# A two-layer cross-attention kernel: the second layer's keys are projected behind the first layer's projections, and their two transfers are issued by Pool instead of SP

## The chip, the cores and the metric

One Trainium2 chip, 8 cores. Every core does the same work for one of the 8 items of the batch and never talks to the others. The metric is the device time of the slowest core in microseconds; before the change it is 330.31 us, the median of three runs (329.68, 330.31, 334.85).

## The reference, cut to what matters

```python
# layer 0: x (256 rows) attends to ctx (1601 rows) and to itself; 16 heads of 16
h = concat([ctx, x]); q = x @ q_w + q_b; k, v = split(h @ kv_w + kv_b)
a = softmax(mask(q @ k.T / 16)) @ v
a = rmsnorm(a @ out_w + out_b + x) * postnorm_w
x = gelu(a @ mlp_w1 + mlp_b1) @ mlp_w2 + mlp_b2 + x
# layer 1: the new x attends to the same ctx; 32 query heads of 8, 8 key heads
q = x @ Wq + bq; k = ctx @ Wk + bk; v = ctx @ Wv + bv
a = softmax(q @ k.T / sqrt(8) + mask) @ v
x = layernorm(a @ Wo + bo + x) * gamma + beta
```

Only q of the second layer depends on the first layer. Its k and v are projections of ctx, which is an input.

## The kernel before

The short path (it is the one that runs; a general one stands behind it for other masks) is a list of small steps, `ORDER`, worked out when the kernel is built. Every engine goes through the same list and issues its own share of each step; semaphores tie the shares together. So the order of steps on each engine is the order of the list, and a step that waits holds everything behind it on its engine.

`order()` is a planner: it has lanes of steps, `parts` gives each step's engines and durations, `needs` gives what must have ended and how much later it may start, and the weights `FAVOUR`, `AHEAD` and `LEAD` decide among steps that are ready. PSUM results go through a ring of five banks (six later), and a step that takes a bank waits for the reader of the step that held it.

The stages on the time axis:

- *Projections* (0 to 25 us): q0 and k0 of the first layer, two blocks of 128 columns each (o = 0, 1), then v0 for six blocks of keys, then v1 0. q and k are needed in three bfloat16 pieces whose sum is the float32 value. ScalarE writes the value and piece 0 (L2236, L2237), VectorE the two rests (L2321 to L2325). SP stores the pieces to a scratch tensor in memory and loads them back in another layout, so that the six products of pieces lie along the partitions (`store_q0`, `store_k0`, `load0`). The last of these loads count up `first_in`.
- *First layer* (34 to 95 us): eight jobs (two blocks of queries, four groups of heads). For each: eight `scan` steps (scores, and their maximum on VectorE), `max`, `turn` (the maximum is turned on TensorE, L2090, copied by ScalarE, and SP writes it as two small rows into the queries, L1922), six `fill` steps (scores again, now less the maximum, L2102; exp on ScalarE), `product` with the values (L2126), `read`, `den`, `spread`, `proj`. `fill n 0` waits until the rows of `turn n` are in. Behind its two rows a turn also issues a large load on SP: turns 0 and 1 the halves of the mask (L1927), 2 and 3 the halves of w_1q (L1929), 4 and 5 those of w_2.
- *Bridge* (95 to 147 us): for each half h of the rows `row`, `square`, `mean`, `invert`, `up`, `cube`, `tanh`, `down`, `q1`: the norm, the MLP and the second layer's q. `q1` is split into three pieces; SP stores them in six transfers (`store_q1`, L1956) and loads them back in two (`load_q1`, L1964). The load needs `clear_q`, Pool's memset of the queries' tile, which lies on the memory of the context and so waits for the last v1 step.
- In the bridge, before the change, stand `k1 0` and `k1 1` (L2043: the keys of the second layer, 16 matmuls of 401 columns, halves of the context side by side), `store_k1` (L1936: two transfers) and `load_k1` (L1943: three transfers), and `v1 1` to `v1 3` (L2053, 0.5 to 2 us each on TensorE).
- *Second layer* (137 us to the end): ten jobs of 13 or 26 scans and as many fills and products. `scan 8 0`, its first step, waits for the queries of half 0 and for the keys (L2074 to L2076).

On SP the order around the change is: ..., `store_k1`, `load_k1`, `store_q1 0`, `load_q1 0`, `flag`, ..., `store_q1 1`, `turn 8`, `load_q1 1`. On Pool, behind its memsets at the start (the last is that of keys1, L1847, which ends at 29.42 us), only `clear_w`, the additions behind `down` and `clear_q` are left.

Of the kernel before, what the change touches and what calls it, by code (L numbers as in the profile page):

```python
# [16 lines left out]
HALVES = H // P  # L17
# [10 lines left out]
RUNS = ((0, 3), (3, 2), (5, 1))  # L28
# [42 lines left out]
L1 = Layer(8, 8, SC, 512)  # L71
HEADS0, HEADS1 = 4 * L0.NG, 4 * L1.NG
KV1 = L1.NG * L1.D
C1 = -(-SC // 4)
# [13 lines left out]
V1_STEPS = -(-L1.NKB // V1_KBS)  # L88
# [18 lines left out]
def parts(step):  # L107

    kind, a = step[0], step[1:]
    columns = lambda n: n / 2400  # L110
    if kind in SPLITS:
        n = {"k0": L0.KEYS // 2, "q0": SQ, "k1": C1}[kind]
# [18 lines left out]
    if kind == "proj":  # L131
# [6 lines left out]
            "clear_q": [("pool", 3.6)], "clear_w": [("pool", 2.0)], "load_w": [("sp", 2.0)], "store_k1": [("sp", 1.3)], "load_k1": [("sp", 1.5)], "store_q1": [("sp", 2.9)], "load_q1": [("sp", 1.3)]}[kind]  # L138


def needs(step):

    kind, a = step[0], step[1:]
    if kind in ("scan", "max", "turn", "fill", "product", "read", "den", "spread", "proj"):
        n = a[0]
# [19 lines left out]
        if kind == "spread":  # L165
            return [(("den", n), 0)]
        return [(("spread", n), 0)] + ([] if first else [(("load_w",), 3.0)]) + ([(("row", qb - 1), 0) for qb in job.qbs if qb] if first else [(("residual", QB - 1 if n >= N0 + HALVED else 0), 0)])
    h = a[0] if a else 0
# [4 lines left out]
            "k1": [(("turn", 0), 0)], "v1": [(("k0", HALVES - 1, 1), 0)], "store_k1": [(("k1", 1), 0)], "load_k1": [(("store_k1",), 2.7)], "clear_q": [(("k1", 1), 0), (("v1", V1_STEPS - 1), 0)], "store_q1": [(("q1", h), -1.2)], "load_q1": [(("store_q1", h), 2.0), (("clear_q",), 0)],  # L173
# [80 lines left out]
AHEAD = {"scan": 1.03, "fill": 1.31}  # L254
FAVOUR = {"row": 11.68, "square": -2.12, "mean": 4.64, "invert": 13.23, "up": 2.73, "cube": -10.38, "tanh": 12.39, "down": 4.09, "q1": -7.18, "max": 15.59, "turn": 0.24, "read": 7.0, "den": 0.08, "spread": 0.09, "proj": -0.02, "scan": 0.04, "product": -0.0, "v0": -0.9, "v1": -1.68, "k1": -1.38, "residual": -0.61, "see": -0.33, "judge": -4.04, "flag": -5.35, "invert0": 0.22, "tanh0": -0.19, "q10": -0.01, "mean0": 3.68, "row0": -2.68, "square0": 4.26, "square1": -1.01, "down1": -0.15, "tanh1": 13.35, "store_k1": -3.24, "store_q1": -1.43, "down0": -0.87, "up1": -5.23, "invert1": 1.81, "cube0": 10.2, "q11": -0.13, "load_k1": 0.18, "mean1": 8.34, "cube1": 26.99, "load_q1": -3.0, "row1": 7.79, "up0": -0.71}
# [1414 lines left out]
def short_path(nc, t, scratch, out, flag_stored, flag_dram, general):  # L1670

    with ExitStack() as ctx:
# [134 lines left out]
        with nc.Block() as block:  # L1807
            @block.gpsimd
            def _(pool):
# [59 lines left out]
            def _(sp):  # L1869
# [14 lines left out]
                for step in ORDER:  # L1884
# [51 lines left out]
                    if kind == "store_k1":  # L1936
                        last = SPLIT_NO["k1", 1] + 1
                        sp.wait_ge(split_step, 3 * last)
                        sp.wait_ge(split_read, 2 * last)
                        for half in range(2):  # L1940
                            sp.dma_start(scratch["kp1"][:, :, 2 * C1 * half:2 * C1 * (half + 1)].rearrange("c g k -> g c k"),
                                         pc_k1[64 * half:64 * half + 64].rearrange("g c i k -> g c (i k)")).then_inc(k1_stored, 16)
                    if kind == "load_k1":  # L1943
                        sp.wait_ge(k1_stored, 32)
                        sp.wait_ge(made, MADE["keys1"])
                        for c0, n in RUNS:
                            sp.dma_start(keys1[L1.D * c0:L1.D * (c0 + n)],
                                         scratch["kp1"][0:n].rearrange("c (d g) k -> (c d) g k", g=L1.NG)).then_inc(k1_in, 16)
# [599 lines left out]
```

## Time and profile before

| | us |
|---|---|
| median of the runs | 330.31 |
| the profiled execution | 330.91 |
| its span on the slowest core (core 5) | 329.2 |
| spans of the cores | 321.2 to 329.2 |
| busy: TensorE / VectorE / ScalarE / Pool | 267.3 / 221.1 / 168.7 / 34.9 |

The lines of the page that cut the span into 40 slices of 8.2 us, where a digit is the busy share in tenths and PEclk is the granted clock of TensorE:

```profile
PE   7881619999898920395999999999999999999960
...
PEclk9798757999999995587999999999999999999996
DMA  7989693332001494304100000000000000000001
```

TensorE is busy nearly all of the time from slice 6 on (49 us), with one hole in slices 14 to 16 (115 to 140 us), where the DMA engines are busy and PEclk falls to 5. The span begins at the first instruction; the 1.7 us between it and the execution's own time lie outside it.

### The profile page before, as it was taken

The numbers are of one execution on the slowest core, as the hardware profiler recorded it, in microseconds if no ns is written. First come the engines' busy times: TensorE is split into PE (matmuls) and PEld (weight loads), VectorE is DVE, ScalarE is ACT, GpSimd is POOL, SyncE is SP. The second block draws the span as 40 slices with busy tenths as digits, with TensorE's granted clock in tenths as the row PEclk, the third lists the DMA queues.
The fourth block names the chain that finished last, engine by engine and source line by source line (L and its number), as shares of the span: only waits on it lengthen the run. The fifth ranks groups of instructions, "written<-read, shape, count | busy, mean of one in ns | idle before, by whom it ended". The sixth has DMA issues, their size and how long they took to land.

```text
span 329.2 us, 6723 instructions; the slowest of 8 cores (321.2 to 329.2 us)
## 1 busy us (share of the span) xinstructions
PE 267.3 (81%) x2611; PEld 150.2 (46%) x2611; DVE 221.1 (67%) x471; ACT 168.7 (51%) x337; POOL 34.9 (11%) x36
## 2 busy tenths in 40 slices
PE   7881619999898920395999999999999999999960
PEld 2560206777696910271454455434434444344440
DVE  6790826888258560269989999989997988921131
ACT  1510006786946040001578653776686676889830
POOL 8895000000020230010000000000000000000000
PEclk9798757999999995587999999999999999999996
DMA  7989693332001494304100000000000000000001
GB/s 170 258 179 187 128 191 105 94 135 66 4 16 18 106 106 62 50 1 83 16 2 1 2 2 2 1 2 2 2 0 2 3 0 2 0 2 3 0 4 39
DMA packets 15423, 16.87 MB, mean 51 GB/s; under 512 B 7767, under 2 KB 13800, under 8 KB 15144
## 3 DMA queue, kind: packets, MB, share of 16 engines
q1 hardware_dynamic: 15384, 16.37, 23.4%
q8 instruction: 23, 0.38, 0.5%
q14 instruction: 16, 0.13, 0.1%
HBM read 12.76 MB, written 3.53 MB: 49 GB/s over the span
## 4 chain that ended last, share of the span: by engine, by line
PE 67%; DMA 15%; DVE 6%; SPq 4%; issue 2%; ACT 2%; DVEq 0%; ACTq 0%
PE s_psum L2126 20%; PE s_psum L2082 16%; PE s_psum L2105 13%; DMA s_kp<-s_pc_k 6%; DVE s_m_parts L2349 4%; PE s_psum L2102 3%; DMA s_qp<-s_pc_q 3%; PE s_psum L2191 3%; DMA s_queries<-s_m_turned 2%; PE s_psum L2162 2%; DMA s_hT<-in_ctxT 2%; PE s_psum L2142 2%; SPq L1956 2%; DMA s_queries<-s_qp 1%; PE s_psum L2033 1%
## 5 line engine op out<-in xcount | busy, mean ns | idle before, releaser
L2349 DVE TENSOR_REDUCE s_m_parts<-s_psum 128x1 f32<-128x512 f32 (+3 forms) x272 | 155.4, 628 | 43.9 <-PE s_psum L2082 43.1
L2258 ACT ACTIVATE s_probs<-s_psum 128x512 f32<-128x512 f32 (+1 forms) x256 | 135.6, 599 | 53.7 <-PE s_psum L2105 42.8
L2082 PE MATMUL s_psum<-s_keys,s_queries 128*128 128x512 bf16 (+2 forms) x320 | 91.8, 346 | 36.0 <-DMA s_queries<-s_qp 20.5
L2126 PE MATMUL s_psum<-s_probs,s_values 128*32 128x128 f32 (+3 forms) x1424 | 74.2, 327 | 1.4 <-ACT s_probs L2258 1.0
L2105 PE MATMUL s_psum<-s_queries,s_keys 128*128 128x512 bf16 (+1 forms) x208 | 68.6, 382 | 0.3 <-DMA s_queries<-s_m_turned 0.3
L2082 PEld LDWEIGHTS s_psum<-s_keys,s_queries 128*128 128x128 bf16 x320 | 26.1, 100 | 73.9 <-DMA s_queries<-s_qp 21.1
L2126 PEld LDWEIGHTS s_psum<-s_probs,s_values 128*32 128x32 f32 (+1 forms) x1424 | 35.6, 109 | 33.0 <-ACT s_probs L2258 14.4
L2105 PEld LDWEIGHTS s_psum<-s_queries,s_keys 128*128 128x128 bf16 (+1 forms) x208 | 19.5, 100 | 20.5 <-issue 2.1
L2246 ACT CAST s_m_turned<-s_psum 8x128 bf16<-8x128 f32 (+1 forms) x18 | 4.4, 244 | 35.8 <-PE s_psum L2090 35.7
L2370 DVE RECIPROCAL s_inverse<-s_psum 128x4 f32<-128x4 f32 (+1 forms) x18 | 3.3, 183 | 28.6 <-PE s_psum L2135 28.5
L2102 PE MATMUL s_psum<-s_queries,s_keys 128*128 128x128 bf16 (+1 forms) x192 | 18.4, 227 | 1.6 <-DMA s_queries<-s_m_turned 1.4
L2102 PEld LDWEIGHTS s_psum<-s_queries,s_keys 128*128 128x128 bf16 (+1 forms) x192 | 13.5, 104 | 6.3 <-DMA s_queries<-s_m_turned 1.6
L2290 ACT ACTIVATE s_qf<-s_psum,s_b_q 128x128 f32<-128x128 f32 x4 | 1.3, 367 | 28.1 <-PE s_psum L2200 28.1
L2379 DVE TENSOR_TENSOR s_attended<-s_psum,s_out_T 128x128 f32<-128x128 f32 (+1 forms) x18 | 5.9, 330 | 6.9 <-PE s_psum L2142 6.9
L2033 PE MATMUL s_psum<-s_hT,s_w_qk 128*128 128x256 f32 (+2 forms) x24 | 8.7, 522 | 1.9 <-DMA s_hT<-in_ctxT 1.1
L2142 PE MATMUL s_psum<-s_ident,s_inverse_wide 128*128 128x128 f32 x48 | 9.0, 290 | 0.9 <-DVE s_inverse_wide L2373 0.9
L2191 PEld LDWEIGHTS s_psum<-s_hidden,s_w 128*128 128x128 f32 x64 | 9.3, 227 | 0.5 <-issue 0.3
L2191 PE MATMUL s_psum<-s_hidden,s_w 128*128 128x128 f32 x64 | 9.3, 311 | 0.0
L2162 PE MATMUL s_psum<-s_w_o,s_attended 128*128 128x256 f32 x32 | 8.9, 389 | 0.5 <-DVE s_attended L2379 0.5
L2264 ACT COPY s_out_T<-s_psum 128x128 f32<-128x128 f32 (+1 forms) x18 | 5.6, 309 | 7.1 <-PE s_psum L2126 6.8
L2142 PEld LDWEIGHTS s_psum<-s_ident,s_inverse_wide 128*128 128x128 f32 x48 | 7.2, 190 | 3.5 <-DVE s_inverse_wide L2373 1.8
L1860 POOL MEMSET s_w_o<- 128x2048 f32 x1 | 1.8, 1804 | 65.3 <-PE s_psum L2126 65.3
(113 smaller groups left out, 221.3 us busy)
## 6 DMA issues: line engine op xcount, KB each, us to landing
s_mask<-in_mask SPq DMA_DIRECT2D x2, 800.5 KB, 7.2
s_w_1q<-in_w_1q SPq DMA_DIRECT2D x2, 640.0 KB, 5.4
s_hT<-in_ctxT SPq DMA_DIRECT2D x1, 1152.0 KB, 12.3
s_keys<-s_kp SPq DMA_DIRECT2D x2, 528.8 KB, 6.1
s_w<-in_w SPq DMA_DIRECT2D x2, 512.0 KB, 5.0
s_queries<-s_qp SPq DMA_DIRECT2D x2, 384.0 KB, 7.8
s_queries<-s_qp SPq DMA_DIRECT2D x4, 192.0 KB, 4.5
s_keys<-s_kp SPq DMA_DIRECT2D x2, 352.5 KB, 7.2
```

What stands on the lines that cost most here:

```text
L1956: sp.dma_start(scratch["qp1"][o, c0:c0 + n, :, c].rearrange("c p q -> p c q"), pc_q1[:, o, piece_no:piece_no + 1, c].to_broadcast([P, n, P ...
L2033: last = mm(ps[:, 0:n], w_qk0[:, i, w0:w0 + P], hT[:, i, c0:c0 + n], start=(i == 0), stop=(i == HALVES - 1))
L2082: last = mm(ps[:, i * w:(i + 1) * w], q, k, start=True, stop=True)
L2102: last = mm(ps[0:r, j * P:(j + 1) * P], keys0[:, head, k0:k0 + r], queries0[:, head, job.q], start=True, stop=True)
L2105: last = mm(ps[0:r].rearrange("p (h q) -> p h q", q=job.NQ), keys1[:, job.G, k0:k0 + r], queries1[:, head:head + job.UNIT_HEADS, job.q], s ...
L2126: last = mm(out_ps[32 * j:32 * j + 32, 0:job.NQ], v, p, start=(kb == 0), stop=(kb == job.layer.NKB - 1))
L2142: last = mm(ps[:, qb * P:(qb + 1) * P], inverse_wide[:, n % 2, 4 * qb:4 * qb + 4].rearrange("p j r -> p (j r)"), ident[:], start=True, sto ...
L2162: last = mm(sum1_ps[:, qb * H:(qb + 1) * H], attended[:, n % 2, i * P:(i + 1) * P], w_o1[:, job.G], start=False, stop=(job.G == L1.NG - 1) ...
L2191: last = mm(ps[:, 0:P], w_2[:, f, o * P:(o + 1) * P], hidden[:, f * P:(f + 1) * P], start=(f == 0), stop=(f == NF - 1))
L2258: nc.scalar.activation(probs[0:r, unit % NPROB], bank(step)[0:r], ACT.Exp).then_inc(probs_ready, 1)
L2349: dve.tensor_reduce(largest, bank(step)[:, 0:len(heads) * w].rearrange("p (j k) -> p j k", k=w), AX.X, ALU.max)\
L2379: dve.tensor_tensor(attended[:, n % 2, c], bank(step)[:, c], out_T[:, n % 2, c], ALU.mult).then_inc(multiplied, 1)
```

## The change

`k1 0` and `k1 1` no longer need `turn 0` but the last k0 step; the planner puts them, and `store_k1`, right behind the v0 steps and ahead of `v1 0`. The code that issues the transfers of `store_k1` and `load_k1` is taken out of SP's program and put into Pool's, with one wait added to the store: it waits until the second block of the first layer's queries and keys has been loaded (`first_in[1]`). The planner's costs for the two steps are Pool's now, and `load_k1` is due 24 us behind the store in its reckoning. v1 1 to v1 3 stay in the bridge; in the new order v1 1 and v1 2 stand ahead of `down 0 0`, and v1 3 behind `q1 0`, as before. The weights are new, which exchanges some neighbouring steps.

```diff
-            ... "store_k1": [("sp", 1.3)], "load_k1": [("sp", 1.5)], ...
+            ... "store_k1": [("pool", 2.0)], "load_k1": [("pool", 3.0)], ...
-            "k1": [(("turn", 0), 0)], ... "load_k1": [(("store_k1",), 2.7)], ...
+            "k1": [(("k0", HALVES - 1, 1), 0)], ... "load_k1": [(("store_k1",), 24.0)], ...
-AHEAD = {"scan": 1.03, "fill": 1.31}
-FAVOUR = {"row": 11.68, "square": -2.12, ...}
+AHEAD = {"scan": 1.03, "fill": 0.96}
+FAVOUR = {"row": 8.41, "square": -2.27, ...}
@@ in Pool's program
+                    if kind == "store_k1":
+                        last = SPLIT_NO["k1", 1] + 1
+                        pool.wait_ge(split_step, 3 * last)
+                        pool.wait_ge(split_read, 2 * last)
+                        pool.wait_ge(first_in[HALVES - 1], 16 * 4)
+                        for half in range(2):
+                            pool.dma_start(scratch["kp1"][:, :, 2 * C1 * half:2 * C1 * (half + 1)].rearrange("c g k -> g c k"),
+                                         pc_k1[64 * half:64 * half + 64].rearrange("g c i k -> g c (i k)")).then_inc(k1_stored, 16)
+                    if kind == "load_k1":
+                        pool.wait_ge(k1_stored, 32)
+                        for c0, n in RUNS:
+                            pool.dma_start(keys1[L1.D * c0:L1.D * (c0 + n)],
+                                         scratch["kp1"][0:n].rearrange("c (d g) k -> (c d) g k", g=L1.NG)).then_inc(k1_in, 16)
@@ in SP's program
-                    if kind == "store_k1":
-                        ... (the same two transfers, without the wait for first_in)
-                    if kind == "load_k1":
-                        ... (the same three transfers, with a wait for Pool's memset of keys1)
```

## Rows read from the trace of the kernel before

**Rows 1.** Waits, longest first (who waits <- for whom: us in total, times, longest).
```profile
PE s_psum L2082 <- DMA s_queries<-s_qp: 20.5, 1, 20.5
```

**Rows 2.** Chain of waits (start us, us, what).
```profile
121.22 10.61 DMA s_qp<-s_pc_q
```

**Rows 3.** Timeline of the SP queue (start us, us, engine line op out<-in xcount).
```profile
57.94 0.47 SPq L1929 DMA_DIRECT2D s_w_1q<-in_w_1q  x1
...
62.19 1.19 SPq L1922 DMA_DIRECT2D s_queries<-s_m_turned  x2
...
107.16 1.35 SPq L1941 DMA_DIRECT2D s_kp<-s_pc_k  x2
...
112.66 1.24 SPq L1947 DMA_DIRECT2D s_keys<-s_kp  x3
...
113.94 7.69 SPq L1956 DMA_DIRECT2D s_qp<-s_pc_q  x6
...
131.89 1.30 SPq L1964 DMA_DIRECT2D s_queries<-s_qp  x2
...
147.42 2.93 SPq L1956 DMA_DIRECT2D s_qp<-s_pc_q  x6
...
153.42 1.28 SPq L1964 DMA_DIRECT2D s_queries<-s_qp  x2
```

**Rows 4.** Busy time by stretch (PE, PEld, DVE, ACT, POOL; PEclk, DMA share, GB/s).
```profile
147.40:152.00 4.60, 1.30 (x8) 0.52 (x7) 4.40 (x12) 0.26 (x1) 0.00 (x0) 1.00 0.38 86
...
152.00:153.40 1.40, 1.39 (x6) 0.32 (x4) 1.40 (x3) 0.00 (x0) 0.00 (x0) 0.77 0.00 1
```

**Rows 5.** Timeline of PE, around the second stop.
```profile
100.70 2.92 PE L2050 MATMUL s_psum<-s_hT,s_w_v 128*64 128x401 f32 x16
...
111.18 1.11 PE L2200 MATMUL s_psum<-s_x,s_w_1q 128*128 128x128 f32 x8
...
137.34 1.46 PE L2082 MATMUL s_psum<-s_keys,s_queries 128*128 128x512 bf16 x3 [20.46 <-DMA s_queries<-s_qp]
```

**Rows 6.** Timeline of DVE, from the end of the first layer on.
```profile
103.43 0.58 DVE L2321 TENSOR_TENSOR s_rest<-s_xf,s_pc_k 128x401 f32<-128x401 f32 x1
...
104.94 0.69 DVE L2431 SCALAR_TENSOR_TENSOR s_hidden<-s_cubic,s_up 128x512 f32<-128x512 f32 x1
...
112.99 0.29 DVE L2442 CAST s_pc_q<-s_qf 128x256 bf16<-128x256 f32 x1 [1.18 <-ACT s_qf L2290]
...
116.40 2.17 DVE L2422 TENSOR_SCALAR s_cubic<-s_cubic 128x512 f32<-128x512 f32 x1 [0.70 <-ACT s_cubic L2281]
```

**Rows 7.** Timeline of POOL, same stretch.
```profile
114.78 3.51 POOL L1856 MEMSET s_queries<- 128x4096 f32 x1 [4.14 <-issue]
```

**Rows 8.** Busy time by stretch; PEclk where the clock falls and returns.
```profile
122.00:123.00 1.00, 0.00 (x0) 0.00 (x0) 0.97 (x2) 0.00 (x0) 0.00 (x0) 0.52 0.93 111
...
142.00:143.00 1.00, 1.00 (x6) 0.57 (x4) 0.61 (x2) 0.00 (x0) 0.36 (x1) 0.74 0.00 0
```

**Rows 9.** Timeline of PE before and in the first layer.
```profile
23.70 1.89 PE L2060 MATMUL s_psum<-s_w_v,s_hT 128*128 128x64 f32 x16
...
33.80 3.58 PE L2082 MATMUL s_psum<-s_keys,s_queries 128*128 128x353 bf16 x11 [8.21 <-DMA s_keys<-s_kp]
...
46.85 0.77 PE L2082 MATMUL s_psum<-s_keys,s_queries 128*128 128x353 bf16 x2 [6.51 <-DMA s_keys<-s_kp]
...
65.54 0.61 PE L2102 MATMUL s_psum<-s_queries,s_keys 128*65 128x128 bf16 x8
```

**Rows 10.** Busy time by stretch; DMA share in the first layer and behind the keys' load.
```profile
53.00:63.00 10.00, 9.73 (x153) 7.19 (x152) 8.73 (x25) 7.42 (x17) 0.00 (x0) 0.96 0.30 102
...
112.60:121.20 8.60, 4.28 (x39) 4.05 (x38) 6.34 (x10) 2.90 (x5) 3.51 (x1) 1.00 0.83 99
...
121.20:131.90 10.70, 0.00 (x0) 0.00 (x0) 1.95 (x5) 1.26 (x2) 0.00 (x0) 0.54 0.53 73
```

**Rows 11.** The page, part 6 (issue xcount, KB each, us to landing).
```profile
s_w_1q<-in_w_1q SPq DMA_DIRECT2D x2, 640.0 KB, 5.4
```

More of the change, by code:

```diff
@@ L137, in parts @@
             "residual": [("pe", columns(8 * P))], "see": [("act", 1.5)], "judge": [("dve", 0.5)], "flag": [("pe", 0.1), ("dve", 0.1)],
-            "clear_q": [("pool", 3.6)], "clear_w": [("pool", 2.0)], "load_w": [("sp", 2.0)], "store_k1": [("sp", 1.3)], "load_k1": [("sp", 1.5)], "store_q1": [("sp", 2.9)], "load_q1": [("sp", 1.3)]}[kind]
+            "clear_q": [("pool", 3.6)], "clear_w": [("pool", 2.0)], "load_w": [("sp", 2.0)], "store_k1": [("pool", 2.0)], "load_k1": [("pool", 3.0)], "store_q1": [("sp", 2.9)], "load_q1": [("sp", 1.3)]}[kind]
 def needs(step):
@@ L172, in needs @@
             "see": [(("turn", 1), 6.0)], "judge": [(("see", QB - 1), 0)], "flag": [(("judge",), 0)],
-            "k1": [(("turn", 0), 0)], "v1": [(("k0", HALVES - 1, 1), 0)], "store_k1": [(("k1", 1), 0)], "load_k1": [(("store_k1",), 2.7)], "clear_q": [(("k1", 1), 0), (("v1", V1_STEPS - 1), 0)], "store_q1": [(("q1", h), -1.2)], "load_q1": [(("store_q1", h), 2.0), (("clear_q",), 0)],
+            "k1": [(("k0", HALVES - 1, 1), 0)], "v1": [(("k0", HALVES - 1, 1), 0)], "store_k1": [(("k1", 1), 0)], "load_k1": [(("store_k1",), 24.0)], "clear_q": [(("k1", 1), 0), (("v1", V1_STEPS - 1), 0)], "store_q1": [(("q1", h), -1.2)], "load_q1": [(("store_q1", h), 2.0), (("clear_q",), 0)],
             "clear_w": [(("product", N0 - 1, L0.NKB - 1), 0)], "load_w": [(("clear_w",), 0)]}.get(kind, [])
@@ L253 @@
 FILLS = 4
-AHEAD = {"scan": 1.03, "fill": 1.31}
-FAVOUR = {"row": 11.68, "square": -2.12, "mean": 4.64, "invert": 13.23, "up": 2.73, "cube": -10.38, "tanh": 12.39, "down": 4.09, "q1": -7.18, "max": 15.59, "turn": 0.24, "read": 7.0, "den": 0.08, "spread": 0.09, "proj": -0.02, "scan": 0.04, "product": -0.0, "v0": -0.9, "v1": -1.68, "k1": -1.38, "residual": -0.61, "see": -0.33, "judge": -4.04, "flag": -5.35, "invert0": 0.22, "tanh0": -0.19, "q10": -0.01, "mean0": 3.68, "row0": -2.68, "square0": 4.26, "square1": -1.01, "down1": -0.15, "tanh1": 13.35, "store_k1": -3.24, "store_q1": -1.43, "down0": -0.87, "up1": -5.23, "invert1": 1.81, "cube0": 10.2, "q11": -0.13, "load_k1": 0.18, "mean1": 8.34, "cube1": 26.99, "load_q1": -3.0, "row1": 7.79, "up0": -0.71}
+AHEAD = {"scan": 1.03, "fill": 0.96}
+FAVOUR = {"row": 8.41, "square": -2.27, "mean": 4.9, "invert": 15.2, "up": -0.2, "cube": -11.3, "tanh": 10.22, "down": 8.57, "q1": -8.42, "max": 11.09, "turn": 0.25, "read": 10.68, "den": 0.09, "spread": 0.09, "proj": -0.02, "scan": 0.04, "product": -0.01, "v0": -0.43, "v1": -1.68, "k1": -1.42, "residual": -0.63, "see": -0.18, "judge": -4.14, "flag": -4.53, "invert0": -0.44, "tanh0": -0.96, "q10": 0.23, "mean0": 3.42, "row0": -1.57, "square0": 4.05, "square1": -3.27, "down1": -0.15, "tanh1": 11.94, "store_k1": 1.72, "store_q1": 2.28, "down0": -0.67, "up1": -5.8, "invert1": 1.91, "cube0": 13.48, "q11": -0.28, "load_k1": -2.77, "mean1": 4.03, "cube1": 31.24, "load_q1": -3.98, "row1": 7.78, "up0": -0.71}
 PRODUCTS = [("product", n, kb) for n, job in enumerate(JOBS) for kb in range(job.layer.NKB)]
@@ L1935, in _ @@
                         sp.dma_start(flag_dram, flag[:]).then_inc(flag_stored, 16)
-                    if kind == "store_k1":
[L1937 to L1942, printed above, removed]
-                    if kind == "load_k1":
[L1944 to L1948, printed above, removed]
                     if kind == "store_q1":
```

## The prediction

> **What bounds the kernel now.** I read the waits first. The largest stop of TensorE is at line 2082: 20.5 us in one piece, behind the transfer of the second layer's queries [rows 1]. The change touches what lies around it, so I followed the chain of waits back from it: a single store of query pieces took 10.61 us to land [rows 2]. The SP timeline says why. The twelve query stores come in two groups of six, one per half of the rows. The first group is issued from 113.94 us on, right behind the store of the key pieces (107.16) and the load of the keys (112.66), 0.62 and 1.23 MB by their shapes (3 and 6 times 64 x 1604 numbers of 2 bytes) on the same queue; the load that waits for all six can only be issued at 131.89. The second group is issued at 147.42 with nothing ahead of it, and its load goes at 153.42 [rows 3]. So the same six stores took 17.95 us behind the keys and at most 6.0 us alone; alone they were probably done sooner, as the DMA engines were busy for 0.38 of 147.4 to 152 and for 0.00 of 152 to 153.4 [rows 4]. The stop is mostly a queue in front of the queries, not the queries themselves.
>
> **Step 1, the two projections leave the bridge between the layers.** k1 0 and k1 1 take TensorE 2.92 us from 100.70 on, and they sit ahead of the step q1 0, which ends at 112.29 [rows 5]. Their splits hold VectorE too: three instructions from 103.43 for the first, after which the second half of hidden can only start at 104.94 [rows 6]. Without them hidden is ready about 1.5 us sooner (104.94 less 103.43), and so are the down products behind it. In the new order v1 2 stands ahead of the down products instead of between them and q1 0, so its time no longer counts there either, but q1 0 then waits some 0.5 us for VectorE's result of the last product (an estimate; the row of a comparable VectorE piece is the 0.29 us cast). The bounds are 1.5 us (only hidden) and 2.9 us (all of the projection). I take 2.3 us.
>
> **Step 2, the SP queue is free when the query pieces are ready.** From the end of q1 0 on TensorE (112.29) to the first store it is 1.65 us [rows 3, 5]; the store came right at the end of the keys' load issue, though VectorE's first piece at 112.99 plus 0.29 was there at 113.3 [rows 6]. Free, the store goes at 113.3: 0.65 us gained.
>
> **Step 3, the query stores have no keys ahead of them.** 17.95 us become those of the second group: at least 4.6 (the end of the stretch that shows traffic) and at most 6.0 us. I take 5.3, as the landing has to be reported after the last traffic. Gain 12.65 us (11.95 to 13.35). The load behind them, 131.89 to TensorE's restart at 137.34 [rows 5], keeps its 5.45 us.
>
> Steps 1 to 3 give 2.3 + 0.65 + 12.65 = 15.6 us, and TensorE restarts at 121.7 us. What is late next? Pool's clearing of queries1, 3.51 us from 114.78 [rows 7]. It waits for the last v1 step, which moves with q1 0, so it would end at 118.29 less 2.3 = 116.0. The query stores land at 113.3 less 2.3 plus 5.3 = 116.3. The two are level; if the clearing did not move at all, 2.0 us of the gain would go. VectorE's half of the MLP for the second rows runs beside the stop as before; its 2.17 us for one tensor_scalar in the middle of Pool's clearing [rows 6, 7] moves along with it. After the restart the same scans follow in the same order up to the second store_q1, so I pass the 15.6 us on to the end whole: behind the stop TensorE is one long busy line, and nothing there waits for a fixed time.
>
> **The clock.** The granted clock was at its upper level (2.4 GHz) until 122 us and at the lower one (1.2 GHz; 0.52 in the first microsecond) from 122 on, TensorE having stood since 116.9; it came back within 142 to 143 (0.74), 5 us after work had restarted [rows 8]. The new stop runs from about 114.6 to 121.7, 7.1 us, and TensorE had stood for 5.1 us when it fell here. So I take it to fall again, with the same slow start behind it: 0. If the clock stays up, the 5.2 us of work between restart and return run in half, 2.6 us less.
>
> **Step 4, what the projections cost in their new place.** They go behind v0 and ahead of v1 0. There TensorE works until 25.6 (23.70 plus 1.89) and then stands 8.21 us, until 33.80, for the first keys; a further 6.51 us pass before 46.85 [rows 9]. 2.92 us fit into the first stop alone. VectorE's two splits, 1.5 us each, end at the latest some 5.2 us behind the matmuls (3.0, and 2.2 if a cast stretches beside one of Pool's memsets as the tensor_scalar above did): 23.70 + 2.92 + 5.2 = 31.8, still ahead of 33.80. Price 0; if this cover were gone, the 6.51 us behind it would absorb them, hence no bound above 0 either.
>
> **Step 5, the transfers in their new place.** Pool issues the store once the first layer's loads have landed, which is when scan 2 0 starts, 46.85, and the load as soon as the store is back, however late the order writes it, since Pool has nothing between them. The moved issues are two stores and three loads; SP loses them (1.35 and 1.24 us of issue, [rows 3]). From 53 to 63 Pool does nothing [rows 10], and what stands behind the transfers in its program is the clearing of w_o1, after the first layer's last product, and of queries1 [rows 7], so their issue costs nothing there. The bytes do. They now meet the masks, w_1q and w_2 and, above all, the small rows of each turn, which fill n waits for. How much engine time they want: behind the keys' load the engines were busy for 0.83 of 8.6 us and 0.53 of 10.7, 12.8 us, of which the six stores alone would be some 1.8 (0.38 of 4.6); so the load takes some 11 us of all engines [rows 4, 10]. From 53 to 63 they are free for 0.70, 7 us in ten: the load fits, but it fills the stretch until past 65. The half of w_1q issued at 57.94 takes 5.4 us to land; turn 3's rows are issued behind it at 62.19, and fill 3 0 (the second four of the eight matmuls at 65.54) runs near 65.8 [rows 3, 9, 11]. That is 3.6 us of margin. Below: 0, all in the free shares. Above: if the other queue doubles w_1q's 5.4 us, turn 3's rows can start only at 68.7 and, with about 1 us for themselves, are 4 us late; the same once more for the mask ahead of turn 2 makes 8 us. I take 2.5 us, nearer to 0, because the load has the free shares first and only one of the two overlaps needs to be bad to come to 4.
>
> **Step 6, the changed weights of the order.** A few fills, products and dens change places with neighbours, with the same instructions. 0, between -1 and +1.5 us.
>
> One rule speaks against Pool as the issuer. First the row: a VectorE tensor_scalar of 128x512 took 2.17 us while Pool's memset ran [rows 6, 7]. The Trainium skill, "SBUF — State Buffer", section "SBUF: two separate sides", says that GpSimd writes the descriptors of its own DMAs and is shut out of a port pair while VectorE runs an instruction in a 2-port mode. That the two block each other this trace agrees with (2.17 us); no run here shows a DMA from Pool. By that rule only the keys would come later, and the sum would stay as it is until they come later than the queries (rival F).
>
> **The sum** against this execution's own 330.9 us: -15.6 + 2.5 = -13.1, so 317.8. The median of the runs shown is 330.3, 0.6 below; that gives 317.2, and I say 317.5, as step 6 leans up.
>
> **Rivals.**
> *A, the forecast*: 317.5, its own range 315 to 320.5. Chance 0.60.
> *B, the first layer pays*: the rows of turns 2 and 3 come 4 us late each. For it: they share a queue with the halves of the mask and of w_1q [rows 11]. Against: engines busy for 0.30 only. 330.3 - 15.6 + 8 = 322.7. Chance 0.17. "DMA: Bandwidth & Descriptors", section "Queues, rings and completion order", has each DMA engine go round its queues packet by packet; by that rule SP's transfers are at worst halved in speed while Pool's last, which is this case and not D.
> *C, the stop stays*: the 17.95 us are the stores' own and only steps 1 and 2 count: 330.3 - 3 + 2.5 = 329.8. Against: the second group [rows 3]. Chance 0.06.
> *D, slower*: in the first layer the rows of turns 1 to 3 are held by the key transfers as the query stores were, 12.65 us each, less the 3.6 us of margin, 9.05: 27.2 - 15.6 = +11.6, 341.9. It needs Pool's queue to hold a row of SP's as a transfer ahead on the same queue does, and no row shows that. It makes the kernel slower from a hold of 8.8 us per turn on (3 x 5.2 = 15.6). Chance 0.03.
> *E, better*: step 5 costs nothing (330.3 - 15.6 = 314.7), or the clock stays up besides (312.1). Chance 0.12.
> *F, Pool's transfers are so slow that the keys, not the queries, come last*: they have from 46.9 to 121.7, 75 us, where SP needed 107.16 to 131.89 at most for all. With keys 8 us late it gives 317.5 + 8 = 325.5. Chance 0.02.
>
> **How the numbers follow.** A change of 2% is 6.6 us, about what a measurement of this kernel can tell from none; faster means below 323.7. A, E and most of B lie there: 0.60 + 0.12 + 0.12 = 0.84. The rest of B, C and F: 0.05 + 0.06 + 0.02 = 0.13. D: 0.03. The range goes from 313, which takes in most of E, to 324, which takes in most of B; what it leaves out is C, D, F and their edges.
>
> **What would show it.** In the changed profile: the wait of line 2082 for the queries falls from 20.5 to about 7 us; the first query store is issued near 111, its load near 116.4, TensorE restarts near 121.7; k1's matmuls stand near 24 us and the next wait for keys shrinks by about 3; the clock still falls once in the stop; Pool's queue carries 1.85 MB between 47 and 70; between 47 and 100 the first layer is 1 to 4 us longer. The prediction is wrong if the queries' load is issued later than 119, or if fills of the first layer wait for the turned rows for more than 5 us in all.

## The result, and the profile after

The kernel with the change takes 335.0 us (median of 20 runs), the kernel before 330.4 us in the runs taken beside it. Half of the 20 runs, the profiled one among them, were in a slower state, mostly with cores of one die at a lower granted clock, and the ratio leaves such runs out on both sides: it is 1.0074, with a 95% interval of 1.0041 to 1.0106, a little slower, or 332.8 us beside the 330.4. The forecast was 317.5 us, in a range of 313 to 324. The first profile (slowest core 5, span 337.5 us) gives the lines down to the clock; stretches are compared on a second profile of the same kernel, called e0_after, whose slowest core (core 1) has a span of 336.2 us.

The page of the changed kernel, the span in 40 slices of 8.4 us:

```profile
PE   5984619509998997395999999999999999999940
...
PEclk9797555956999999587899999999999999999965
DMA  6888698962120102304100000000000000000001
...
q0 software_dynamic: 272, 1.85, 4.1%
...
s_w_1q<-in_w_1q SPq DMA_DIRECT2D x2, 640.0 KB, 10.1
```

The last line is of the page's part 6: a half of w_1q now takes 10.1 us to land, for 5.4 before [rows 11]. Pool's queue (q0) carries the 1.85 MB. Counted from 0, the hole of TensorE that stood in slices 14 to 16 before is now one slice, the 16th, at 3 tenths. A new hole stands in the 7th and 8th (59 to 76 us), with TensorE at 5 and 0 tenths, and the granted clock is at 5 in the 8th.

The waits of TensorE in the changed kernel, first profile, core 5 (who waits <- for whom: us in total, times, longest):

```profile
PE s_psum L2102 <- DMA s_queries<-s_m_turned: 13.1, 2, 11.7
PE s_psum L2082 <- DMA s_keys<-s_kp: 12.5, 2, 6.5
PE s_psum L2082 <- DMA s_queries<-s_qp: 7.6, 1, 7.6
```

The wait for the second layer's queries is 7.6 us where it was 20.5 [rows 1]. The first line is the new stop: line 2102 is a `fill` of the first layer, and it waits for the two small rows that hold the turned maximum. Before the change the slowest core waited 1.4 us there:

```profile
PE s_psum L2102 <- DMA s_queries<-s_m_turned: 1.4, 1, 1.4
```

The timeline of TensorE, SP and Pool on the same core shows what surrounds it (start us, us, engine line op, then in brackets the idle time before and what ended it):

```profile
24.48 2.92 PE L2050 MATMUL s_psum<-s_hT,s_w_v 128*64 128x401 f32 x16
...
35.83 3.73 PE L2082 MATMUL s_psum<-s_keys,s_queries 128*128 128x353 bf16 x11 [6.50 <-DMA s_keys<-s_kp]
...
75.53 0.61 PE L2102 MATMUL s_psum<-s_queries,s_keys 128*128 128x128 bf16 x4 [11.67 <-DMA s_queries<-s_m_turned]
...
59.39 1.19 SPq L1935 DMA_DIRECT2D s_queries<-s_m_turned  x2
60.63 0.46 SPq L1942 DMA_DIRECT2D s_w_1q<-in_w_1q  x1
...
76.95 1.19 SPq L1935 DMA_DIRECT2D s_queries<-s_m_turned  x2
...
129.27 2.94 SPq L1956 DMA_DIRECT2D s_qp<-s_pc_q  x6
...
134.88 1.29 SPq L1964 DMA_DIRECT2D s_queries<-s_qp  x2
...
49.22 1.51 POOL L1857 DMA_DIRECT2D s_kp<-s_pc_k  x2 [20.01 <-DMA s_keys<-s_kp]
...
57.67 1.55 POOL L1862 DMA_DIRECT2D s_keys<-s_kp  x3 [6.95 <-DMA s_kp<-s_pc_k]
```

Pool issues the three loads of the keys at 57.67; SP issues the rows of turn 2 at 59.39, behind them by 1.7 us. The rows are 2 KB in all. `fill 2 0` starts at 75.53, 16.1 us later. In e0_after, core 1, it is the same: rows issued at 59.37, `fill 2 0` at 75.66 after 11.8 us of waiting. Everything else in these lines is as meant: the projections at 24.48, the query stores and their load 5.61 us apart (129.27 to 134.88) where it was 17.95 [rows 3].

The clock fell in this new stop too. In e0_after, core 1, by stretch (us; busy time and count of PE, PEld, DVE, ACT, POOL; PEclk, DMA share, GB/s):

```profile
68.00:72.00 4.00, 0.00 (x0) 0.00 (x0) 0.00 (x0) 0.00 (x0) 0.00 (x0) 0.50 0.67 79
...
75.70:80.00 4.30, 4.30 (x42) 3.36 (x46) 1.63 (x4) 2.82 (x5) 0.00 (x0) 0.50 0.21 40
80.00:82.00 2.00, 2.00 (x28) 1.44 (x20) 0.70 (x3) 0.90 (x3) 0.00 (x0) 0.69 0.75 294
82.00:86.00 4.00, 4.00 (x60) 2.78 (x60) 3.39 (x11) 3.51 (x9) 0.00 (x0) 1.00 0.03 6
```

The granted clock is 0.50 (the 1.2 GHz level) from 68 us on, and work that starts again at 75.7 runs at that level until within 80 to 82. So the stop costs its own length and some 5 us of work at half speed behind it. Over the whole first layer the clock was at that level for 19.8 us at the median of the cores in e0_after, and for 6.9 us before the change.

**The balance by stretch.** Each column is the median over the eight cores, in us. "First layer" goes from TensorE's second start after the first layer's keys (46.85 in [rows 9]) to the clearing of w_o1 on Pool, which waits for the last product of that layer. "To the store" ends at the first query store, "to the load" at the load of the queries, "to the restart" at `scan 8 0`, "rest" at the end of the span.

| kernel | start | first layer | to the store | to the load | to the restart | rest |
|---|---|---|---|---|---|---|
| before | 46.0 | 47.6 | 18.6 | 16.4 | 5.7 | 191.9 |
| e0_after | 47.1 | 61.7 | 16.8 | 5.0 | 5.7 | 193.7 |

The gain is there: 1.8 us to the store and 11.4 us behind it, 13.2 in all. The first layer takes back 14.1, and the rest of the kernel another 1.8. These sum to 2.7 us, and 0.7% of 330.4 is 2.4. The starts differ by a microsecond, but they spread over 38 to 52 us between cores and runs of any of these kernels.

What the DMA engines did in the new stop is in the trace's record of single packets. Here they are for e0_after, core 1, by size and by the time at which they stood on their engines:

| packets | of | bytes | first start | last end | mean us of one |
|---|---|---|---|---|---|
| mask, half (its last 114 of 128) | 114 | 6404 | 55.7 | 59.0 | 0.28 |
| key load | 28 | 25,664 | 60.0 | 67.7 | 3.6 |
| w_1q, half | 128 | 5120 | 64.5 | 76.5 | 0.47 |
| key load | 12 | 25,664 | 67.2 | 70.8 | 2.9 |
| rows of turn 2 | 4 | 256 | 69.9 | 70.7 | 0.08 |
| key load | 8 | 25,664 | 70.0 | 74.1 | 3.4 |
| rows of turn 2 | 4 | 256 | 73.3 | 74.1 | 0.08 |

The key load is 48 packets of 25,664 bytes, one for each partition row it writes (24, 16 and 8), and each holds its engine for about 3.3 us, where a packet of the mask takes 0.28. The rows of turn 2 were issued from 59.4 on, and their eight packets get through at 69.9 to 70.7 and at 73.3 to 74.1, right where a wave of key packets ends. The next rows on that core, issued at 77.08 with no key packet about, pass at 78.3 to 79.0. The trace doesn't name the engine of a packet, but the times read like chains: 16 key packets start at 60.0 to 61.1, and each later one starts within 0.1 us of the end of an earlier one (12, then 12, then 8), apart from the rows, which slip in between. So the rows came through behind the third and the fourth large packet of a chain, though by the 1.2 us that the next rows needed they could have been there during the first. In the kernel before, the same load on SP's queue had the same 28, 12 and 8 packets from 114.4 to 129.4, with the query stores' small packets between and behind them. The obstacle of the bridge has been moved into the first layer, with what it did to others.

### The profile page after: what moved, and what is told of

It is laid out like the page before. It is cut to its first block, busy times and chain, and to the rows that moved or that the text cites. A ratio compares the mean times of both kernels' runs of the same rounds, so it can differ in the third digit from the quotient of the medians.

```text
span 337.5 us, 6722 instructions; the slowest of 8 cores (321.4 to 337.5 us)
## 1 busy us (share of the span) xinstructions
PE 276.6 (82%) x2611; PEld 153.8 (46%) x2611; DVE 222.8 (66%) x471; ACT 170.4 (50%) x337; POOL 37.7 (11%) x41
## 3 DMA queue, kind: packets, MB, share of 16 engines
q0 software_dynamic: 272, 1.85, 4.1%
## 4 chain that ended last, share of the span: by engine, by line
PE 68%; DMA 16%; DVE 7%; issue 3%; SPq 2%; ACT 2%; DVEq 0%
PE s_psum L2126 20%; PE s_psum L2082 16%; PE s_psum L2105 14%; DMA s_queries<-s_m_turned 7%; PE s_psum L2102 4%; DMA s_kp<-s_pc_k 3%; PE s_psum L2191 3%; PE s_psum L2162 2%; DMA s_hT<-in_ctxT 2%; DVE s_m_parts L2349 2%; PE s_psum L2142 2%; DMA s_queries<-s_qp 2%; PE s_psum L2135 1%; PE s_psum L2158 1%; DVE s_pc_k L2323 1%
## 5 line engine op out<-in xcount | busy, mean ns | idle before, releaser
L2082 PE MATMUL s_psum<-s_keys,s_queries 128*128 128x512 bf16 (+2 forms) x320 | 95.8, 354 | 20.3 <-DMA s_keys<-s_kp 12.5
L2126 PE MATMUL s_psum<-s_probs,s_values 128*32 128x128 f32 (+3 forms) x1424 | 76.2, 333 | 0.8 <-ACT s_probs L2258 0.8
L2105 PE MATMUL s_psum<-s_queries,s_keys 128*128 128x512 bf16 (+1 forms) x208 | 71.0, 386 | 0.6 <-DMA s_queries<-s_m_turned 0.5
L2082 PEld LDWEIGHTS s_psum<-s_keys,s_queries 128*128 128x128 bf16 x320 | 27.2, 102 | 59.5 <-DVE s_m_parts L2349 16.4
L2102 PE MATMUL s_psum<-s_queries,s_keys 128*128 128x128 bf16 (+1 forms) x192 | 19.7, 237 | 13.1 <-DMA s_queries<-s_m_turned 13.1
L2105 PEld LDWEIGHTS s_psum<-s_queries,s_keys 128*128 128x128 bf16 (+1 forms) x208 | 19.5, 101 | 19.8 <-ACT s_probs L2258 3.2
L2102 PEld LDWEIGHTS s_psum<-s_queries,s_keys 128*128 128x128 bf16 (+1 forms) x192 | 14.4, 110 | 18.0 <-DMA s_queries<-s_m_turned 13.6
L2379 DVE TENSOR_TENSOR s_attended<-s_psum,s_out_T 128x128 f32<-128x128 f32 (+1 forms) x18 | 6.0, 331 | 10.4 <-PE s_psum L2142 10.4
L2162 PE MATMUL s_psum<-s_w_o,s_attended 128*128 128x256 f32 x32 | 9.7, 419 | 0.5 <-DVE s_attended L2379 0.5
L2135 PEld LDWEIGHTS s_psum<-s_pick,s_out_T 128*128 128x128 f32 x48 | 7.4, 196 | 2.6 <-ACT s_out_T L2264 1.5
L2236 ACT ACTIVATE s_xf<-s_psum,s_columns 128x353 f32<-128x353 f32 (+2 forms) x6 | 3.4, 570 | 10.0 <-PE s_psum L2050 7.6
## 6 DMA issues: line engine op xcount, KB each, us to landing
s_w_1q<-in_w_1q SPq DMA_DIRECT2D x2, 640.0 KB, 10.1
```

The lines of the kernel that those rows point to most:

```text
L2082: last = mm(ps[:, i * w:(i + 1) * w], q, k, start=True, stop=True)
L2102: last = mm(ps[0:r, j * P:(j + 1) * P], keys0[:, head, k0:k0 + r], queries0[:, head, job.q], start=True, stop=True)
L2105: last = mm(ps[0:r].rearrange("p (h q) -> p h q", q=job.NQ), keys1[:, job.G, k0:k0 + r], queries1[:, head:head + job.UNIT_HEADS, job.q], s ...
L2126: last = mm(out_ps[32 * j:32 * j + 32, 0:job.NQ], v, p, start=(kb == 0), stop=(kb == job.layer.NKB - 1))
L2135: last = mm(ps[:, 4 * qb:4 * qb + 4], out_T[:, n % 2, qb * P:(qb + 1) * P], pick[JOBS[n].layer][:], start=True, stop=True)
L2162: last = mm(sum1_ps[:, qb * H:(qb + 1) * H], attended[:, n % 2, i * P:(i + 1) * P], w_o1[:, job.G], start=False, stop=(job.G == L1.NG - 1) ...
```

## The experiments

The theory after these traces, called H below: the packets of the key load hold the rows of turn 2, whoever issues them, so what counts is when they run. Its rivals: the rows suffer from the queue that they share with w_1q; or the slow part is Pool as an issuer; or the changed order makes the loss. Ratios are to the kernel before on the same chip, with 95% intervals.

**e0_after: the same kernel again, with a second profile.** No edit.

> The changed kernel itself, for a profile to set beside the others. Theory P (large packets): Pool's load of the second layer's keys goes out as 48 packets of 25,664 bytes, about 3.3 us each (median in the trace's packet records), three on some engines, and the two small rows of turn 2 wait until they are through. Then one wait of TensorE at fill 2 0 (line 2102) for the turned rows of 10 to 14 us, the wait for the second layer's queries at 7 to 8 us, time 330 to 336. Rival B (bytes): what holds the rows is the sum of bytes on the engines, not the size of packets; for this run it expects the same.

Measured: 337.17 us, ratio 1.0136 (1.0009 to 1.0264). The wait at `fill 2 0` is 9.3 to 11.8 us on the eight cores; the table above is from it.

**e1_no_load: the three loads of the keys left out.** The second layer then scores against keys that were never loaded.

```diff
-                    if kind == "load_k1":
-                        pool.wait_ge(k1_stored, 32)
-                        for c0, n in RUNS:
-                            pool.dma_start(keys1[...], scratch["kp1"][...]).then_inc(k1_in, 16)
...
-                                pe.wait_ge(k1_in, 16 * len(RUNS))
```

> The three transfers of load_k1 are left out, and the wait for them at scan 8 0; the second layer then reads keys of constant value, so the output is not the reference's. Store and projections stay early. P and B both expect the wait at fill 2 0 to go back to under 2 us and the time to about 315 to 318 (330.3 less the 12.9 us that the wait for the queries lost, less about 2 for the projections). A third theory, O (the new order or the early projections cost the time, or the store does), expects 322 or more and a wait or a longer first layer that stays.

Measured: 322.1 us, ratio 0.9685 (0.9605 to 0.9765). The wait in the first layer is gone (1.0 us at the median of the cores, for 11.5 with the load), and the first layer takes 48.9 us. So the stores alone, still early on Pool, don't hold the rows. But the time is 4 us above the 318 that was expected: the first layer is still 1.3 us longer than before, the rest of the kernel 2.0, and the gain in the bridge is 13.2 us instead of 14.9. e4 looks at the rest.

**e2_late_load: the load held back until the first layer's last product.**

```diff
                         pool.wait_ge(k1_stored, 32)
+                        pool.wait_ge(product, FIRST_PRODUCT[N0])
```

> Pool's load of the keys waits in addition for the last product of the first layer, so it runs from about 95 to 107 us, behind all turns of the first layer and ahead of the first query store at about 111. P and B: 315 to 318, wait at fill 2 0 under 2 us, wait for the queries 7 to 8 us. If the load still ran into the query stores, the wait for the queries would be 10 us or more and the time 318 to 322. O: 322 or more.

Measured: 322.62 us, ratio 0.970 (0.9608 to 0.9792), the same as without the load, and like it 4 to 5 us above what was expected. Two lines of its slowest core, the load on Pool and TensorE's restart:

```profile
101.27 1.56 POOL L1863 DMA_DIRECT2D s_keys<-s_kp  x3 [48.25 <-PE s_psum L2127]
...
128.30 1.46 PE L2083 MATMUL s_psum<-s_keys,s_queries 128*128 128x512 bf16 x3 [6.97 <-DMA s_queries<-s_qp]
```

The load's packets run from 102.5 to 117.0 here, beside the MLP, when TensorE waits for no transfer, and the first query store's packets pass from 118.5 on. One added wait turns the ratio from 1.007 into 0.970: the trouble is when the load runs.

**e3_small: the load early as in the change, but cut into 24 transfers, one per run and head**, so that packets are of 3208 and 6416 bytes.

```diff
                         for c0, n in RUNS:
-                            pool.dma_start(keys1[L1.D * c0:L1.D * (c0 + n)],
-                                         scratch["kp1"][0:n].rearrange("c (d g) k -> (c d) g k", g=L1.NG)).then_inc(k1_in, 16)
+                            for g in range(L1.NG):
+                                pool.dma_start(keys1[L1.D * c0:L1.D * (c0 + n), g],
+                                             scratch["kp1"][0:n].rearrange("c (d g) k -> (c d) g k", g=L1.NG)[:, g]).then_inc(k1_in, 16)
```

> The same load at the same place on Pool, but as 24 transfers, one per run of pieces and key head, so that a packet is 3,208 bytes instead of 25,664; the bytes are the same. P: the rows pass between the small packets, the wait at fill 2 0 falls to under 4 us, time 316 to 322. B: the rows wait as before, 8 to 14 us, time 328 to 336.

Measured: 330.39 us, ratio 0.995 (0.9856 to 1.0044): neither expectation whole. TensorE's waits moved by one turn:

```profile
67.36 0.40 PE L2103 MATMUL s_psum<-s_queries,s_keys 128*128 128x128 bf16 x4 [1.74 <-DMA s_queries<-s_m_turned]
...
76.93 0.61 PE L2103 MATMUL s_psum<-s_queries,s_keys 128*128 128x128 bf16 x4 [4.65 <-DMA s_queries<-s_m_turned]
```

Turn 2's rows now pass at 62.6 to 63.4 (core 5, issued at 60.90), between key packets, and `fill 2 0` waits 1.7 us at most. So the size of the packets was what held them, or the slower pace at which Pool issues 24 transfers, which this edit changes as well (11.9 us on the slowest core, where the three took 1.55):

```profile
57.14 11.87 POOL L1863 DMA_DIRECT2D s_keys<-s_kp  x24 [4.47 <-DMA s_kp<-s_pc_k]
```

No run separates the two. And key packets now stand on the engines of core 5 from 60.6 to 79.2; the two halves of w_1q stretch from 63.2 to 78.7, and turn 3's rows (issued at 66.38) pass among them at 69.8 to 74.8: 3.0 to 7.0 us of waiting at `fill 3 0`. The first layer takes 56.8 us, which is still 8 of the 13 us that the load costs it (61.7 less 48.9). This second effect is the one that step 5 had in mind.

**e4_old_order: the kernel before with its order untouched, except that the projections and the store go behind v0 and the load late.**

```diff
+MOVED = [("k1", 0), ("k1", 1), ("store_k1",)]
+ORDER = [step for step in ORDER if step not in MOVED]
+ORDER[ORDER.index(("v1", 0)):ORDER.index(("v1", 0))] = MOVED
+ORDER.remove(("load_k1",))
+ORDER.insert(ORDER.index(("clear_w",)), ("load_k1",))
... (both transfers in Pool's program as in the change, and in the load)
+                        pool.wait_ge(product, FIRST_PRODUCT[N0])
```

> The kernel before with its own order and weights, in which only k1 0, k1 1 and store_k1 are moved behind the v0 steps, and Pool issues the store where the change puts it and the load behind the first layer's last product. If the new order as such costs time (from the restart behind the queries to the end e2_late_load takes 193.2 to 194.5 us, the kernel before 190.6 to 192.8), this kernel is 1 to 3 us faster than e2_late_load, a ratio of 0.96 to 0.967. If the order is neutral, it equals e2_late_load, 0.97, and its last stretch is as long.

Measured: 317.46 us, ratio 0.9596 (0.9556 to 0.9636): the best of all, and 0.010 below e2, which has the planner's new order. The two intervals just overlap, but e5, timed beside it with the new order, has no run below 318.6 us, and this kernel none above 317.7. Pool's load and SP's two issues around the stop, slowest core:

```profile
94.95 1.55 POOL L1868 DMA_DIRECT2D s_keys<-s_kp  x3 [45.19 <-PE s_psum L2132]
...
111.37 4.25 SPq L1962 DMA_DIRECT2D s_qp<-s_pc_q  x6
...
118.12 1.29 SPq L1970 DMA_DIRECT2D s_queries<-s_qp  x2
```

From the restart to the end it needs 191.4 us, as the kernel before does (191.9); e2, e5 and e0 need 193.4 to 193.8.

**e5_late_sp: the changed kernel, the late load issued by SP.**

```diff
+ORDER.remove(("load_k1",))
+ORDER.insert(ORDER.index(("load_w",)), ("load_k1",))
... (the load in SP's program, with)
+                        sp.wait_ge(product, FIRST_PRODUCT[N0])
```

> The changed kernel with the load of the keys issued by SP again, behind the first layer's last product and ahead of load_w; the store stays with Pool. If the time of the load is what matters and not its queue, this equals e2_late_load (ratio 0.965 to 0.975). If the query stores queue up behind the load because they share its queue, the wait for the queries grows to 9 us or more and the time to 324 or more.

Measured: 319.59 us, ratio 0.9688 (0.962 to 0.9757), against 0.970 for the late load on Pool: no difference to be seen. SP issues it at 95.86, and the stores at 112.67 find the queue free.

**e6_pool_in_place: the kernel before, with both key transfers issued by Pool where they were.**

```diff
+                    if kind == "store_k1":   (in Pool's program)
+                    if kind == "load_k1":    (in Pool's program)
...
-                    if kind == "store_k1":   (in SP's program)
-                    if kind == "load_k1":    (in SP's program)
```

> The kernel before, projections and order unchanged, with both transfers issued by Pool in their old place in the bridge. Theory P (a packet of 25,664 bytes of the other queue is a hold of about 3.3 us and the small packets behind it get few turns): the query stores still wait for the load, the wait for the queries stays at 15 to 20 us, time 326 to 332. Rival R (each engine goes round its queues, so the stores pass between the key packets): the wait for the queries falls to 8 to 12 us and the time to 318 to 323.

Measured: 333.21 us, ratio 1.0053 (1.0015 to 1.0092). The slowest core: the load on Pool, SP's stores and load of the queries, and TensorE's wait.

```profile
117.29 1.58 POOL L1861 DMA_DIRECT2D s_keys<-s_kp  x3 [4.25 <-DMA s_kp<-s_pc_k]
...
114.25 6.45 SPq L1955 DMA_DIRECT2D s_qp<-s_pc_q  x6
...
135.72 1.29 SPq L1963 DMA_DIRECT2D s_queries<-s_qp  x2
...
PE s_psum L2081 <- DMA s_queries<-s_qp: 23.7, 1, 23.7
```

The query stores are now on another queue, and begin 3 us ahead of the key load, and still the load behind them goes only at 135.72, 21.5 us after the first. By their packets (core 7), 1024 of 1536 get through at 115.5 to 119.2, before the first key packet at 119.7. The last 512 pass in three bunches, 124.2 to 126.0, 129.4 to 131.2 and 132.7 to 134.5, right where the waves of 28, 12 and 8 key packets end (127.3, 130.5, 133.7). On cores 4 and 5 all six stores got through ahead of the keys and the load of the queries went after 8.5 us; but then its own packets met the keys (123.0 to 135.5 on core 4), and TensorE started only 15.4 and 16.0 us later. The wait for the queries is 18.7 to 23.7 us on the eight cores, where 15 to 20 was expected and 17.6 to 20.5 was measured before. In the medians over the cores the stores take 14.9 us instead of 16.4, and the load behind them 8.2 instead of 5.7: nothing is won.

**e7_rows_act: the changed kernel, the rows of turns 2 and 3 issued by ScalarE's queue**, away from the masks and w_1q.

```diff
-                        for c in range(2):
+                        for c in range(2 if n not in (2, 3) else 0):
... (in ScalarE's program, behind the copy of the turned maximum)
+                        if n in (2, 3):
+                            act.wait_ge(m_read, n + 1)
+                            for c in range(2):
+                                act.dma_start(queries0[...], m_turned[...]).then_inc(m_in[n % M_RING], 16)
```

> The changed kernel, with the small rows of turns 2 and 3 issued by ScalarE on its own queue instead of SP's. Theory P: turn 2's rows wait for Pool's packets whatever queue they come from, so the wait at fill 2 0 stays at 8 to 13 us; time 331 to 337. Rival F (the rows are held by the transfers ahead of them on SP's own queue, which Pool's load slows): the wait at fill 2 0 falls under 3 us, time 318 to 324.

Measured: 335.39 us, ratio 1.0169 (1.012 to 1.0218). Its waits, slowest core:

```profile
PE s_psum L2102 <- DMA s_queries<-s_m_turned: 12.6, 2, 11.3
```

Alone on their queue the rows still wait, 7.8 to 11.5 us at `fill 2 0` over the cores: issued at 55.4 on core 2, they pass at 63.3 to 64.6 and 68.7 to 69.6. The rival "SP's queue is the obstacle" falls.

**e8_sp_early: the changed kernel, the early load issued by SP**, just ahead of turn 2.

```diff
+ORDER.remove(("load_k1",))
+ORDER.insert(ORDER.index(("turn", 2)), ("load_k1",))
... (the load in SP's program instead of Pool's)
```

> The changed kernel with the load of the keys issued by SP itself, as soon as Pool's store is back, just ahead of turn 2's rows. If the place in the first layer is what costs and not the issuer, turn 2's rows queue behind the load on SP's own queue: wait at fill 2 0 of 9 to 14 us, ratio 1.005 to 1.025. If Pool's queue as such is the fault (its packets shut SP's out more than a transfer ahead on the same queue would), the wait falls under 6 us and the ratio to 0.99 or less.

Measured: 334.17 us, ratio 1.0107 (1.0036 to 1.0179), beside 1.0074 for the change. TensorE waits 9.0 to 11.1 us at `fill 2 0`; the slowest core has

```profile
PE s_psum L2105 <- DMA s_queries<-s_m_turned: 11.3, 2, 9.8
```

So Pool as an issuer is not the slow part either: the early load costs the same from both queues.

**e9_part_early: only the first of the three loads (24 of the 48 packets) early, the others held back as in e2.**

```diff
                         for c0, n in RUNS:
+                            if c0:
+                                pool.wait_ge(product, FIRST_PRODUCT[N0])
```

> The changed kernel, in which Pool issues only the first of the three load transfers early (24 of the 48 packets) and the other two behind the first layer's last product. Theory P (turn 2's rows pass in the gaps between waves of key packets, so their wait goes with the number of waves): with 24 packets in place of 48 the wait at fill 2 0 falls from about 10.7 to 3 to 6 us and the ratio to 0.975 to 0.99. If it is the first transfer alone, by its width over few partitions, that holds the rows, the wait stays at 9 us or more and the ratio at 1.00 or more.

Measured: 322.61 us, ratio 0.9718 (0.9684 to 0.9752). Slowest core:

```profile
PE s_psum L2104 <- DMA s_queries<-s_m_turned: 3.1, 2, 1.9
```

Half of the packets hold the rows for 0 to 1.9 us, not for half of the 9 to 12 us that all of them cost. On core 3 the 24 packets take 1.8 us each and run from 56.5 to 61.3; turn 2's rows, issued at 55.95, pass at 60.0 to 61.3. I expected 3 to 6 us of waiting and a ratio of 0.975 to 0.99, so what TensorE pays is not proportional to the packets. A reading that fits: TensorE has other work for 4.5 us behind the issue of the rows (on this core until 60.4; in the changed kernel from 59.39 to 63.86, where its stop begins), which covers most of a hold of 5.3 us, but not one of 14.8.

The stretches of all these kernels, as in the table above. In e2, e4 and e9 Pool issues the load ahead of the clearing that marks the end of the first layer (1.6 us of issue in e2 and e4, 1.0 in e9), so 1 to 2 us of "to the store" are counted under "first layer".

| kernel | first layer | to the store | to the load | to the restart | rest |
|---|---|---|---|---|---|
| e1_no_load | 48.9 | 16.8 | 5.0 | 5.7 | 193.9 |
| e2_late_load | 51.1 | 14.7 | 5.0 | 5.8 | 193.8 |
| e3_small | 56.8 | 16.8 | 5.2 | 5.8 | 193.8 |
| e4_old_order | 49.7 | 14.9 | 5.5 | 5.6 | 191.4 |
| e5_late_sp | 48.1 | 16.8 | 5.0 | 5.6 | 193.4 |
| e6_pool_in_place | 47.8 | 18.6 | 14.9 | 8.2 | 192.2 |
| e7_rows_act | 61.8 | 16.8 | 5.0 | 5.6 | 193.5 |
| e8_sp_early | 60.7 | 16.8 | 5.0 | 5.7 | 194.0 |
| e9_part_early | 50.4 | 16.7 | 5.4 | 5.6 | 193.3 |

## Why the prediction was wrong

**Step 5 failed.** It put +2.5 us on the transfers in the first layer, with 8 as the upper bound. The first layer went from 47.6 to 61.7 us, and against e1 (48.9) the load is worth 12.8 of it: 10.4 us more of waiting for turned rows (11.5 for 1.0 to 1.1 in e1 and before), and 2.4 that are left, which fit the 5 us of work at the lower clock. The other 1.3 us, which e1 has without the load, were not traced. Three things were wrong in it.

- It reckoned in shares of all the engines' time ("free for 0.70") and in the doubling of w_1q's 5.4 us, as if small transfers and large ones shared an engine evenly. The rows that spoke against it were on the table: six query stores that took at most 6.0 us alone took 17.95 with this very load [rows 3]. I read them as the effect of being behind it on one queue. e6, e7 and e8 show that another queue, for the load or for the rows, takes nothing off the wait.
- It looked for the damage at turn 3, behind w_1q, and at the mask ahead of turn 2. The damage was at turn 2's own rows, 2 KB issued 1.7 us behind the load. The half of w_1q did take 10.1 us for 5.4, nearly the doubling, but it was issued behind turn 2's rows and had landed when turn 3's were issued at 76.95. Only where the packets were made small (e3) did turn 3 become the place.
- It had no term for the clock, as it expected no long stop in the first layer. For the bridge the clock's fall was forecast rightly: the PEclk line of the page has 5 in slice 16 again.

The mechanism that happened is rival D's, for one turn rather than for three. It was given 0.03 because no row showed that one queue holds another. That was true; but no row showed the opposite either, and the ordinary reading of an unknown price would have been to keep its measured size, 12 us, as the upper bound of step 5. The range would then have reached at least 330.3 - 15.6 + 12.65 = 327.4, and the chances been far more even. The measured 332.8 lies above even that: steps 1 to 3 gave 13.2 us instead of 15.6, and the lower clock and the new order cost time as well. Rival B named the Trainium skill, "DMA: Bandwidth & Descriptors", section "Queues, rings and completion order": each engine goes round its queues and takes one packet, which can be many descriptors, before it turns to the next. The trace does not show which of its records belong to one such packet, so no run here shows whether the engines kept to that rule. The conclusion drawn from it, "at worst halved", did not hold: in e3, with small records, the rows pass 1.7 to 2.5 us after their issue, but in the changed kernel they pass only behind three and four records of 3.3 us in a row, 10.5 to 14.8 us from their issue, where the next turn's rows took 1.2 to 1.9.

**Step 6 was under-sized.** The new order was put at 0, between -1 and +1.5 us. From the restart to the end the kernels with it need 193.3 to 194.0 us, those with the old order 191.4 to 192.2: 1.8 us. e5 against e4, both with a late load, differ by 2.1 us in the median. The clock does not explain it: from the restart to 15 us before the end it was at the lower level for 6.7 to 8.5 us in all of these kernels, by the medians, with either order. Which of the exchanged steps costs it was not tried.

**Steps 1 and 2, 2.95 us together, came to 1.8** (18.6 to 16.8, from the end of the first layer to the first query store; the core that they were read from was the longest before, with 19.2). I did not separate the two.

**Step 3 was right in kind, and sized on the slowest core.** The load of the queries follows their stores by 5.61 us on the slowest core of the changed kernel where 5.3 was said, and 5.0 at the median. But the 17.95 of [rows 3] was the longest of the eight cores; the median was 16.4, so the gain was 11.4, not 12.65. And one thing more is next in line: in e0_after, e1, e2 and e5 the load is issued at the very end of Pool's clearing of queries1 (0.03 us behind it in the median), which the prediction had seen as level. The query stores themselves may be shorter than 5.0 us.

**Step 4 was right.** The projections stand at 24.48 us. The wait for keys behind them shrank from 8.21 [rows 9] to 6.50 us, by 1.7 and not by the 3 that was said, but TensorE's second start after it is no later than before by more than the cores differ (45.7 to 47.1 us in the medians of the changed kernel's two profiles, 46.0 before): no cost to be seen.

**What the forecast was worth without step 5**: e4, where the load meets nobody and the order is old, takes 317.46 us. Its restart stands at 121.3 us at the median of the cores, for 121.7 in the text. That the total also agrees is in part luck: 13 us of gain instead of 15.6, and no 2.5 us for step 5. Of the two tests that the prediction set itself, both came out against it: the queries' load was issued at 134.88, later than 119 (by what the first layer had lost, as the stores themselves took 5.6 us), and the fills of the first layer waited for turned rows for 13.1 us, over 5.

**Open.** Why a packet of this load takes 3.3 us was not tried. It writes 25,664 bytes into one partition row, 7.8 GB/s, where a packet of the mask has 6404 / 0.28 us, 23 GB/s, and in e9, where only 24 of them ran, such a packet took 1.8 us; but on core 2 of e7 the first 24 also took 1.9 us each, though all 48 were issued. So the size alone does not set it. Whether e3 was helped by small packets or by their slower issue is open too, and the 1.8 us of the new order have no named step.

## What to carry to other kernels

Moving a transfer out of a stop moves what it does to its neighbours as well: before you cost it by its bytes, look at what small, urgent transfers are issued within its duration in the new place, and take as the upper bound the longest hold that the same transfer has caused where it stood. Here another queue was no way around a load of large packets, and another time was: one wait on the last product of the first layer turned a loss of 0.7% into a gain of 3%. A planner's new weights come with such an edit and should be timed without it: the old order with the same move was 2 us better still in the part behind the restart, and gave the best kernel, with a ratio of 0.9596.

## What the runs showed of the hardware

- Eight packets of 256 bytes were held for 8 to 15 us by 48 packets of 25,664 bytes (turn 2's rows, issued at 59.4, through at 69.9 to 74.1), and TensorE waited as long when the rows came from ScalarE instead of SP (7.8 to 11.5 us) and when the load came from SP instead of Pool (9.0 to 11.1 us). With packets of 3208 and 6416 bytes and the same total, issued more slowly, the rows issued at 60.9 passed at 62.6 to 63.4.
- What TensorE pays is not proportional: 24 of the 48 packets cost it at most 1.9 us at that fill, all 48 cost 9.3 to 11.8.
- The 5120-byte packets of w_1q took 0.47 us beside the load and 0.27 when alone.
- In a stop of 11.8 us in the first layer the granted clock fell to 0.50, and it returned some 5 us after work had begun again, as in the bridge before [rows 8].
